# A reordered lead, and a state-space output that needs one table product instead of two

## The edit

- Lead, coefficients: the phase is brought into range by adding and subtracting 1.5 * 2^23 and clipping, in seven VectorE operations instead of eleven. GpSimd makes one table for y (cosine in the upper 64 rows, sine in the lower 64) and a matrix `merge` that adds the lower 64 state rows to the upper ones.
- Lead, loads: C's table is loaded directly behind B's, ahead of the coefficients, and both wait for the second row tile rather than the third; the second table of C is no longer loaded.
- Lead, order: norms of tile j are placed inside the statistics of tile j+1; the transposes alternate between two pairs of PSUM banks; the fourth tile's norm is applied on VectorE; the first product with D follows the second product with B; the variance of x1 is taken on ScalarE as squares of each residual quarter, with the mean known from the earlier norms; each x1 norm is applied half on ScalarE and half on VectorE.
- All passes: at the end of each own block a product with `merge` adds the state's parts in PSUM, VectorE multiplies the sum by the one table behind the carry copy, and each quarter of y takes one product.

```diff
+        g.tensor_tensor(merge[:, 0:64], id_f[:, 0:64], id_f[:, 64:128],
+                        ALU.add).then_inc(tabs_ok, 1)
...
+        g.tensor_scalar(ytab[:, :], cosraw[:, :], c_s1, None,
+                        ALU.mult).then_inc(coef_p, 1)
+        g.tensor_scalar(sintab[:, :], sinraw[:, :], c_s2, None,
+                        ALU.mult).then_inc(coef_p, 1)
+        g.wait_ge(coef_p, 26)
+        g.tensor_tensor(ytab[:, :], ytab[:, :], sintab[:, :],
+                        ALU.add).then_inc(tabs_ok, 1)
...
-        g.wait_ge(u_in[0], 16)
+        g.wait_ge(u_in[3], 16)
         g.dma_start(bt[:, :], d_in["bt"]).then_inc(b_in, 16)
+        g.dma_start(w1[:, :], d_in["ca"]).then_inc(c_in, 16)
         coefficients(g)
         g.wait_ge(u_in[1], 16)
-        g.dma_start(w1[:, :], d_in["ca"]).then_inc(c_in, 16)
-        g.dma_start(w2[:, :], d_in["cb"]).then_inc(c_in, 16)
...
+        def square_x(k, c):
+
+            s_.wait_ge(x_mean, k + 1)
+            if c < 3:
+                s_.wait_ge(y_hd, 3 * k + c + 1)
+            else:
+                s_.wait_ge(x1_ok, k + 1)
+            if 4 * k + c >= 2:
+                s_.wait_ge(x_sq, 4 * k + c - 1)
+            s_.activation(sqout[c % 2],
+                          ubuf[spill[k][0]][:, 512 * c:512 * c + 512],
+                          AF.Square, bias=nmx[k],
+                          accum_out=ssq[k][:, c:c + 1]).then_inc(x_sq, 1)
+
+        def lead_root_x(k):
+            s_.wait_ge(x_sq, 4 * (k + 1))
+            s_.activation(ssq[k], ssq[k], AF.Identity,
+                          accum_out=ssum[k]).then_inc(x_sum, 1)
+            s_.wait_ge(x_sum, k + 1)
+            s_.activation(sd_x[k], ssum[k], AF.Sqrt, bias=c_eps,
+                          scale=1.0 / D).then_inc(x_sd, 1)
+
+        def lead_apply_x(k):
+            s_.wait_ge(x_nm, k + 1)
+            s_.activation(lead_xn(k)[:, 0:1024],
+                          ubuf[spill[k][0]][:, 0:1024], AF.Identity,
+                          scale=rs_x[k], bias=nm_x[k]).then_inc(xn_ok, 1)
...
         evac_a(0, 0)
         sqrt_a(2)
+        evac_a(0, 1)
         apply_a(0, 2)
-        evac_a(0, 1)
         sqrt_a(3)
-        apply_a(0, 3)
         evac_a(0, 2)
         evac_a(0, 3)
         root_y(0)
+        for c in range(4):
+            square_x(0, c)
+        lead_root_x(0)
         root_y(1)
-        root_x(0)
-        apply_x(0)
+        lead_apply_x(0)
+        square_x(1, 0)
         evac_x(0, 0)
-        root_x(1)
-        apply_x(1)
+        for c in range(1, 4):
+            square_x(1, c)
+        lead_root_x(1)
+        lead_apply_x(1)
         evac_x(0, 1)
...
+                t.wait_ge(tabs_ok, 7)
             t.wait_ge(scan_ok, blk + 1)
+            if b % 2 == 1:
+                t.matmul(bu_bank(q)[:, 0:BLK], merge[:, :], zst[:, :],
+                         start=True, stop=True)
             t.matmul(bu_bank(q)[:, 511:512], rmat[:, :],
                      zst[:, BLK - 1:BLK], start=True,
                      stop=True).then_inc(carry_mm, 1)
...
             if qu == 0:
-                t.wait_ge(cs_ok, 2 * (own + 1))
+                t.wait_ge(cs_ok, own + 1)
...
             t.matmul(y_bank(q, k, qu), cz[own % 2][:, tk], w1[:, dq],
-                     start=(q >= 1), stop=False)
-            t.matmul(y_bank(q, k, qu), sz[own % 2][:, tk], w2[:, dq],
-                     start=False, stop=True).then_inc(y_mm, 1)
+                     start=(q >= 1), stop=True).then_inc(y_mm, 1)
...
-        transposes(0, 0, t1buf[0], a_app, 1)
-        transposes(0, 1, t1buf[1], a_app, 2)
+        lead_transposes_a(0)
+        lead_transposes_a(1)
         bu_product(0, 0)
-        transposes(0, 2, t1buf[0], a_app, 3)
-        transposes(0, 3, t1buf[1], a_app, 4)
-        skip_products(0)
+        lead_transposes_a(2)
+        lead_transposes_a(3)
         carry(0, 0)
         bu_product(0, 1)
+        skip_products(0)
         carry(0, 1)
         for qu in range(4):
             y_quarter(0, 0, qu)
         for qu in range(4):
             y_quarter(0, 1, qu)
         t.wait_ge(x1_ok, 1)
-        for k in range(NO[0]):
-            transposes(0, tj["x", k], xnbuf, xn_ok, k + 1, xt_bank)
+        lead_transposes_x(0)
+        lead_transposes_x(1)
...
+        v.tensor_scalar(ph_q[:, :], ph_p[:, :], 1.0 / TWO_PI, ROUND,
+                        ALU.mult, ALU.add).then_inc(coef, 1)
+        v.wait_ge(coef, 7)
+        v.tensor_scalar(ph_r[:, :], ph_q[:, :], -ROUND, -TWO_PI, ALU.add,
                         ALU.mult).then_inc(coef, 1)
-        v.wait_ge(coef, 7)
-        v.tensor_copy(ph_i, ph_q[:, :]).then_inc(coef, 1)
         v.wait_ge(coef, 8)
-        v.tensor_copy(ph_r[:, :], ph_i).then_inc(coef, 1)
+        v.tensor_tensor(ph_q[:, :], ph_r[:, :], ph_p[:, :],
+                        ALU.add).then_inc(coef, 1)
         v.wait_ge(coef, 9)
-        v.scalar_tensor_tensor(ph_p[:, :], ph_r[:, :], -TWO_PI, ph_p[:, :],
-                               ALU.mult, ALU.add).then_inc(coef, 1)
-        v.wait_ge(coef, 10)
-        v.tensor_scalar(ph_r[:, :], ph_p[:, :], PI, None,
-                        ALU.is_gt).then_inc(coef, 1)
-        v.wait_ge(coef, 11)
-        v.scalar_tensor_tensor(ph_p[:, :], ph_r[:, :], -TWO_PI, ph_p[:, :],
-                               ALU.mult, ALU.add).then_inc(coef, 1)
-        v.wait_ge(coef, 12)
-        v.tensor_scalar(ph_r[:, :], ph_p[:, :], -PI, None,
-                        ALU.is_lt).then_inc(coef, 1)
-        v.wait_ge(coef, 13)
-        v.scalar_tensor_tensor(ph_p[:, :], ph_r[:, :], TWO_PI, ph_p[:, :],
-                               ALU.mult, ALU.add).then_inc(phase_ok, 1)
+        v.tensor_scalar(ph_p[:, :], ph_q[:, :], PI, -PI, ALU.min,
+                        ALU.max).then_inc(phase_ok, 1)
...
-            if b % 2 == 1:
-                v.wait_ge(scan_ok, blk + 1)
-                go = OT[q] + 2 * (b // 2)
-                i = (go // 2) % 2
-                if go >= 4:
-                    v.wait_ge(y_mm, 4 * (go - 2))
-                v.tensor_tensor(cz[i][:, :], costab[:, :], zst[:, :],
-                                ALU.mult).then_inc(cs_ok, 1)
-                v.tensor_tensor(sz[i][:, :], sintab[:, :], zst[:, :],
-                                ALU.mult).then_inc(cs_ok, 1)
...
         def carry_copy(q, b):
             blk = blk0(q) + b
             v.wait_ge(carry_mm, blk + 1)
             v.tensor_copy(zinit, bu_bank(q)[:, 511:512]).then_inc(carry_ok,
                                                                   1)
+            if b % 2 == 1:
+                go = OT[q] + 2 * (b // 2)
+                if go >= 4:
+                    v.wait_ge(y_mm, 4 * (go - 2))
+                v.tensor_tensor(cz[(go // 2) % 2][:, :],
+                                bu_bank(q)[:, 0:BLK], ytab[:, :],
+                                ALU.mult).then_inc(cs_ok, 1)
...
+        def lead_residual(k, c):
+
+            ub = ubuf[spill[k][0]]
+            v.wait_ge(y_rs, k + 1)
+            v.wait_ge(a_app, front_of(k) + 1)
+            uc = ub[:, 512 * c:512 * c + 512]
+            v.scalar_tensor_tensor(
+                uc, y_bank(0, k, c), rs_y[k], uc, ALU.mult,
+                ALU.add).then_inc(y_hd if c < 3 else x1_ok, 1)
+
+        def lead_mean_x(k):
+
+            v.wait_ge(y_sh, k + 1)
+            v.tensor_tensor(nmx[k], shift[:, k:k + 1], mv_a[k][:, 0:1],
+                            ALU.subtract).then_inc(x_mean, 1)
+
+        def lead_norm_x(k):
+            v.wait_ge(x_sd, k + 1)
+            v.reciprocal(rs_x[k], sd_x[k]).then_inc(x_rs, 1)
+            v.wait_ge(x_rs, k + 1)
+            v.tensor_tensor(nm_x[k], nmx[k], rs_x[k],
+                            ALU.mult).then_inc(x_nm, 1)
+
+        def lead_apply_x(k):
+            v.wait_ge(x_nm, k + 1)
+            v.tensor_scalar(lead_xn(k)[:, 1024:2048],
+                            ubuf[spill[k][0]][:, 1024:2048], rs_x[k],
+                            nm_x[k], ALU.mult, ALU.add).then_inc(xn_dve, 1)
...
         stats_a(0, 0)
         stats_a(0, 1)
-        norm_a(0, 0)
         stats_a(0, 2)
-        norm_a(0, 1)
         evac_half_a(0)
         stats_a(0, 3)
-        norm_a(0, 2)
         evac_half_a(1)
         norm_a(0, 3)
+        lead_apply_a(3)
+        scan(0, 0)
         evac_half_a(2)
-        scan(0, 0)
         evac_half_a(3)
         carry_copy(0, 0)
         scan(0, 1)
         carry_copy(0, 1)
         stats_y(0, 0)
-        stats_y(0, 1)
+        lead_stats_y1(0)
         norm_y(0, 0)
-        residual(0, 0)
+        lead_mean_x(0)
+        for c in range(4):
+            lead_residual(0, c)
+        for c in range(1, 4):
+            lead_stats_y1(c)
+        lead_norm_x(0)
+        lead_apply_x(0)
         norm_y(0, 1)
-        stats_x(0, 0)
-        residual(0, 1)
-        norm_x(0, 0)
-        stats_x(0, 1)
+        lead_mean_x(1)
+        for c in range(4):
+            lead_residual(1, c)
         evac_half_x(0)
-        norm_x(0, 1)
+        lead_norm_x(1)
```

(137 more changed lines are left out.)

10 lines of the change are left out of this document (2 added, 8 removed).

## The computation

```python
def ssm(u, ...):                                  # u: (4, 4096, 2048)
    Lam_bar = exp(Lam * Delta)                    # 32 complex numbers
    B_bar = ((Lam_bar - 1) / Lam)[:, None] * (B_re + 1j * B_im)
    Bu = einsum('bld,nd->bln', u, B_bar)
    xs = scan(x_t = Lam_bar * x_(t-1) + Bu_t)     # along L
    return 2 * real(einsum('bln,dn->bld', xs, C_re + 1j * C_im)) + D * u

def ffn(x, ...):                                  # each weight is (wq - 128) * scale
    return linear_down(silu(linear_gate(x)) * linear_up(x))

x = x + layernorm(ssm(layernorm(x)))              # x1
x = x + layernorm(ffn(layernorm(x1)))
```

## Where the time went without the edit

| | before |
|---|---|
| time, median of 3 runs (lowest to highest) | 2009.49 us (2008.14 to 2010.57) |
| profiled execution, its own time | 2008.68 us |
| span of the slowest core (of all cores) | 2006.9 us (1989.2 to 2006.9) |
| mean granted TensorE clock, by core | 0.988 to 0.991 |
| TensorE busy, share of the span | 1918.8 us, 96% |
| VectorE / ScalarE / GpSimd busy | 699.8 / 299.9 / 428.2 us |
| TensorE's share of the chain that ended last | 86% |
| DMA's share of that chain | 8% |

### One profiled run, no edit

How to read it: one execution, slowest core, us unless ns; L and a number is a source line. 1 busy time by engine, 2 the same in 40 slices (tenths; PEclk the granted TensorE clock), 3 DMA queues, 4 the chain that set the end, 5 groups by cost and what they waited for, 6 DMA issues and landing times.

```text
span 2006.9 us, 27773 instructions; the slowest of 8 cores (1989.2 to 2006.9 us)
## 1 busy us (share of the span) xinstructions
PE 1918.8 (96%) x10592; PEld 1027.3 (51%) x10592; DVE 699.8 (35%) x1038; ACT 299.9 (15%) x335; POOL 428.2 (21%) x714
## 2 busy tenths in 40 slices
PE   3699999999999999999999999999999999999996
PEld 2588754444444444444444444444444444488852
DVE  5668233343541222344452122232231122231133
ACT  3443100221111000132111000032011000021101
POOL 5245310231321100133222100023121110032200
PEclk9799999999999999999999999999999999999998
DMA  7879976886577442699568543296467544199854
GB/s 203 291 272 324 397 281 217 268 224 189 186 259 256 153 149 87 230 277 230 167 201 301 183 167 145 87 326 182 139 205 258 184 162 167 60 375 392 282 224 164
DMA packets 149648, 444.89 MB, mean 222 GB/s; under 512 B 72592, under 2 KB 72592, under 8 KB 129424
## 3 DMA queue, kind: packets, MB, share of 16 engines
q0 software_dynamic: 74880, 342.39, 49.8%
q1 hardware_dynamic: 74640, 100.73, 17.7%
HBM read 225.76 MB, written 33.55 MB: 129 GB/s over the span
## 4 chain that ended last, share of the span: by engine, by line
PE 86%; DMA 8%; DVE 3%; issue 2%; ACT 1%; POOL 0%; DVEq 0%; SPq 0%; ACTq 0%; POOLq 0%
PE ps L1083 30%; PE ps L1041 27%; PE ps L1053 26%; DMA arena<-wg 6%; DMA arena<-u 1%; PE ps L925 1%; DVE arena L1177 1%; PE ps L955 1%; PE ps L957 1%; PE ps L904 1%; DVE arena L1260 0%; DVE arena L1303 0%; DVE arena L1284 0%; DVE arena L1191 0%; ACT arena L760 0%
## 5 line engine op out<-in xcount | busy, mean ns | idle before, releaser
L1041 PE MATMUL ps<-arena 128*128 128x512 bf16 (+1 forms) x3520 | 648.6, 338 | 17.6 <-DMA arena<-wg 16.4
L1053 PE MATMUL ps<-arena 128*128 128x512 bf16 (+1 forms) x3520 | 646.5, 337 | 3.3 <-ACT arena L876 1.5
L1083 PE MATMUL ps<-arena 128*128 128x512 bf16 x2816 | 608.6, 379 | 0.0
L1041 PEld LDWEIGHTS ps<-arena 128*128 128x128 bf16 x3520 | 344.3, 98 | 289.0 <-issue 25.8
L1053 PEld LDWEIGHTS ps<-arena 128*128 128x128 bf16 x3520 | 344.0, 98 | 270.7 <-issue 6.1
L1083 PEld LDWEIGHTS ps<-arena 128*128 128x128 bf16 x2816 | 275.5, 98 | 331.8
L1355 DVE SCALAR_TENSOR_TENSOR arena<-ps,arena 128x512 bf16<-128x512 f32 (+1 forms) x220 | 141.5, 643 | 717.3 <-PE ps L1053 715.1
L876 ACT ACTIVATE arena<-ps,arena 128x512 bf16<-128x512 f32 (+1 forms) x220 | 132.3, 601 | 1515.7 <-PE ps L1041 1512.3
L614 POOL DMA_DIRECT2D arena<-wg x220 | 124.3, 565 | 616.1 <-PE ps L1041 524.5
L1364 DVE TENSOR_SCALAR arena<-arena 128x5632 bf16<-128x5632 bf16 x76 | 123.8, 1629 | 318.9 <-DMA arena<-wd 318.6
L619 POOL DMA_DIRECT2D arena<-wu x220 | 124.4, 565 | 466.3 <-PE ps L1053 457.1
(11 more groups left out here) (115 smaller groups left out, 497.6 us busy)
## 6 DMA issues: line engine op xcount, KB each, us to landing
arena<-wg POOLq DMA_DIRECT2D x220, 512.0 KB, 5.1
arena<-wu POOLq DMA_DIRECT2D x220, 512.0 KB, 4.7
arena<-wd POOLq DMA_DIRECT2D x76, 1408.0 KB, 6.0
arena<-uprev SPq DMA_DIRECT2D x16, 1024.0 KB, 9.7
arena<-u SPq DMA_DIRECT2D x16, 1024.0 KB, 13.7
x1sp<-arena SPq DMA_DIRECT2D x16, 1024.0 KB, 4.8
arena<-x1sp SPq DMA_DIRECT2D x16, 1024.0 KB, 9.4
out<-arena SPq DMA_DIRECT2D x16, 1024.0 KB, 6.8
```

What stands on the lines that cost most here:

```text
L1041: mm = t.matmul(ffn_bank(p, 2 * hb)[:, 0:n_tok], wgb[b][:, kt * 128:(kt + 1) * 128], xnt[p % 2][:, kt * n_tok:(kt + 1) * n_tok], start=(kt ...
L1053: mm = t.matmul(ffn_bank(p, 2 * hb + 1)[:, 0:n_tok], wub[b][:, kt * 128:(kt + 1) * 128], xnt[p % 2][:, kt * n_tok:(kt + 1) * n_tok], start ...
L1083: mm = t.matmul(s2_bank_ap(p, dg, ti), Hbuf[:, hb * n_tok + ti * 128: hb * n_tok + (ti + 1) * 128], wdp[r][:, o * 512:(o + 1) * 512], star ...
```

## Measured

Run time stayed within half a per cent, down by 0.47%.

| | before | with the change |
|---|---|---|
| time, median | 2010.58 us | 2001.94 us |
| ratio, 95% interval | 1 | 0.9953 (0.9938 to 0.9969) |
| ratio of a second series, beside the experiments | 1 | 0.9945 (0.9919 to 0.9971) |
| span of the slowest core in the profiled execution (all cores) | 2006.9 us (1989.2 to 2006.9) | 2001.5 us (1981.0 to 2001.5) |
| mean span of the eight cores, over all executions compared | 2000.9 us | 1989.1 us (standard error 0.7) |

The kernel is faster by 0.47%, some 9 us, half of the 18 us forecast. Ratios and means leave out executions in which one die ran at a lowered clock.

A forecast was written before the change was run, and what follows sets the result against it. TensorE, busy for 96% of the span, was taken to bound the kernel past 70 us, with a VectorE and ScalarE chain before. Lead 9 us plus passes 9 us made 18 us: 1991 us, range 1982 to 2001 us.

The forecast's parts named there:

- The passes: Work behind the lead: second y product falls away, seven float32 merges come in; forecast to give 9 us.
- The lead: Stretch before the first gate product, a chain through VectorE and ScalarE; the gate was to start about 9 us earlier.
- the first scan was to wait for the tables: Lead: the first scan, at 35.59 us before, would wait for tables at about 30 us; 5 to 6 us gained.
- the way from the first statistics of y to the gate: Lead, 25.9 us before: deferring second-tile statistics and dropping two statistics of x1 saves about 5 us.
- the new merge and the halved products cancel: Lead, between scan and y: the merge adds about 1 us, halved y products give about that back.
- The 1 to 2 us set aside for loading C's table: Lead: loading C's table beside the last row tiles may cost 1 or 2 us.
- Net 9 us: Passes: 12 us saved by dropped y products less 3 us for seven merges.
- The 12 us: Passes: 56 second y matmuls behind the lead fall away, at a 0.216 us step, saving 12 us.
- The 3 us for the merges: Passes: seven float32 merges at an estimated 0.4 us each cost 3 us.
- The new chain: Passes: y waits for merge, carry copy and table product; counted only in the way to slower, not in the 18 us.
- The way to slower: Passes: 14 later tiles each hold TensorE some 2 us, 28 us lost against 18 gained, 2019 us; slower 0.03.

The follow-up runs named there:

- second series: The changed kernel, unaltered, measured once more beside the run with the merge kept but unused: ratio 0.9945, median 2001.04 us.

## Looking back

### Why the prediction was half right

**Main cause of the measured outcome.** The kernel became 0.47% faster because the lead ends earlier: the first gate product starts at 61.1 us instead of 69.6 us (mean of the cores). With the new lead alone, and the passes as before, the kernel took 0.9965 of the time before, 7 us of the 9 us gained. The passes, for which 9 us were forecast, added only 2 to 4 us, on the mean core 4.7 us.

**The lead: right in its steps, a little short in time.** The forecast was 9 us; the traces show the gate 8 to 8.5 us earlier, and the new lead alone is worth 7.1 us on the mean core (standard error 0.7). Where the difference went is not shown. Its inner steps held: the first scan was to wait for the tables at about 30 us and started at 30.70 us behind a 3.2 us wait for them; the way from the first statistics of y to the gate was to shrink by about 5 us and shrank by 4.4 us, from 25.9 to 21.4 us (41.14 to 62.57 us). Between the first scan and the first statistics of y the forecast had the new merge and the halved products cancel; this stretch grew by 0.6 and 1.2 us (mean of the cores, two series). The 1 to 2 us set aside for loading C's table beside the row tiles did not show: no VectorE wait in the lead was for a row tile. Two losses of about 1 us were not seen ahead; they are told at the end.

**The passes: wrong.** The step that failed was "Net 9 us": 12 us of dropped products less 3 us of merges, taken as time one for one because TensorE was busy for 96% of the span and so was held to bound everything past the lead. They gave 4.7 us on the mean core. The mean span of the eight cores, over all compared executions, gives the account (before 2000.9 us):

| step | forecast | TensorE steps | measured on the mean core |
|---|---|---|---|
| new lead alone | -9 us | | -7.1 us (to 1993.8; standard error 0.7) |
| second y products dropped in the passes | -12 us | -12.1 us | -8.7 us (to 1985.1; 1.2) |
| merges put in, result unused | +3 us | +3.0 us | +3.1 us (to 1988.2; 1.2) |
| y fed through the merge | 0 | 0 | +0.9 us (to 1989.1; 0.9) |
| sum | -18 us | | -11.8 us |

- The 12 us was mis-sized as a saving: it is worth 8.7 us. TensorE does bound these stages: with each y product done twice, which puts the 12.1 us back, the mean core took 9.1 us more. But TensorE also waits in them. A gate stage here is the gate and up products of one pass, which hold the SSM of the next; between the kernel with the new lead alone and one with neither second product nor merge in the passes, 12.1 us of work left four such stages and TensorE's waits in them rose from 15.5 to 18.8 us in the profiles, mean of the cores. The fourth, where TensorE waited for next to nothing, gave nearly the bare sum: 8 products fewer (1.7 us) took it from 311.2 to 310.0 us. Stages one and two, which wait for weights, statistics and transposes, gave 2.5 of their 6.9 us (190.2 and 322.5 us to 188.6 and 321.6 us, standard error 1.7). With the products done twice they took only some 3 us more as well.
- Waiting alone does not tell how much comes back, though: stage three waits for weights too (4.6 to 3.9 us in all), yet gave 4.2 us for its 3.5, and took 4.1 us more with the products twice. What sets it apart from the first two, if not the scatter of single executions (standard errors 1.1 and 1.5 us), is not shown.
- The 3 us for the merges was right as work: two float32 matmuls of 256 columns, 0.22 us each, where a bfloat16 one of 256 columns takes 0.109 us. The Trainium skill, page "FP8 and Floating Point Precision", section "TensorE Precision Notes", says that true FP32 takes four passes through the array; the trace agrees, 0.43 us for the pair being four times 0.109.
- The new chain was left at nothing in the passes. In SSM stages three to five the carry of the second block and the first quarter of y stand in the same half block, so TensorE waits some 0.9 us there for merge, copy and table product, 2.8 us in three stages. With y moved one block later the wait vanished from the trace, but the time stayed at 0.9952 of before (with the change 0.9953), so this wait is not shown to be what cost the gain.
- The metric is the slowest of eight cores, and the sum was made for a typical one. The mean core gained 11.8 us; the slowest stood 9.2 us above the mean before and 10.7 us with the change, 7.7 us in 7 executions with each y product done twice and the merges in place. In the profiled execution the slowest core waited 8.6 us for weights in the second gate stage, another core 0.6 us. Whether the wider spread belongs to the change or to chance in 12 executions was not settled.

**The way to slower** was to be y waiting some 2 us at each of 14 tiles, 28 us. The mechanism is there, but with 0.9 us in three places.

### What to carry to other kernels

Before work is taken off the busiest engine, sum that engine's waits in the stage concerned: where it also waits for weights or for another engine, part of what is removed can come back as waiting (here 3.3 of 12.1 us). A stage without waits shows the price of the work itself; how much of it a stage with waits passes on has to be measured: here two passed on about a third, and one all of it. If the time is that of the slowest of several cores, look at the spread of the cores, not at one; the mean of their spans also resolves differences that the slowest hides. A reduction moved onto TensorE is paid in TensorE steps too: here 3.0 us against 12.1 us dropped, measured as 3.1 against 8.7 us.

### What the runs showed of the hardware

**GpSimd stood still during a VectorE operation in the lead, on the path.** Timeline of core 0 with the change:

```profile
26.30 0.32 POOL L554 TENSOR_TENSOR arena<-arena 128x64 f32<-128x64 f32 x1
26.36 1.34 DVE L1378 TENSOR_SCALAR arena<-arena 128x2048 bf16<-128x2048 f32 x1 [0.24 <-DVE arena L1284]
26.59 1.90 POOL L556 TENSOR_SCALAR arena<-arena 128x256 f32<-128x256 f32 x1
28.48 0.92 POOL L558 TENSOR_SCALAR arena<-arena 128x256 f32<-128x256 f32 x1
```

The first of two equal GpSimd operations takes 1.90 us, the second 0.92 us; the first one's start falls into VectorE's new norm of the fourth tile. On core 5 the same happens to a smaller operation, 1.31 us where the next equal one takes 0.31 us. The first scan waits for these tables on all eight cores (1.2 to 3.2 us), so about 1 us of the lead was lost to moving that norm to VectorE. The Trainium skill, page "SBUF — State Buffer", section "SBUF: two separate sides", says that VectorE, when it runs in a two-port mode or reads two SBUF inputs, and GpSimd share one pair of ports under an exclusive lock, and that whichever starts second waits for the whole of the other's instruction. On core 0 the trace agrees, the long operation ending 0.79 us after VectorE's; which mode the norm ran in is not shown. On core 3 it agrees in part: the norm started 0.49 us before the end of a GpSimd operation and took 1.57 us, only 0.2 us longer than elsewhere.

**TensorE's clock was halved for some microseconds in the lead on some cores.** Busy time by stretch with the change (PE, PEld, DVE, ACT, POOL, granted clock, DMA share, GB/s), core 0:

```profile
34.00:38.00 4.00, 2.88 (x31) 2.48 (x29) 1.48 (x4) 0.00 (x0) 1.06 (x3) 1.00 1.13 415
```

and core 5:

```profile
34.00:38.00 4.00, 4.00 (x30) 3.04 (x28) 0.84 (x2) 0.00 (x0) 1.39 (x3) 0.58 1.13 414
```

On core 5 the granted clock is 0.58 in this stretch: TensorE fell to its lower level (1.2 GHz) for 3.4 us after it had waited twice for VectorE, 0.84 and 1.14 us. The second product with B then took 3.26 us, on core 0 at the full 2.4 GHz 1.91 us. In the first profile two cores had this and started the gate at 62.5 and 62.7 us, the other six at 59.6 to 61.3 us. In the second series five of eight had it. It does not occur in this stretch of the kernel before. The two waits alone do not decide it. On core 5 and, below it, on core 2, which waited longer and kept a granted clock of 1.00 from 34 to 38 us, they read:

```profile
32.12 0.35 PE L1033 MATMUL ps<-arena 128*128 128x1 f32 x2 [0.84 <-DVE arena L1300]
...
33.62 3.26 PE L1016 MATMUL ps<-arena 128*128 128x256 bf16 x16 [1.14 <-DVE arena L1306]
```

```profile
31.69 0.35 PE L1033 MATMUL ps<-arena 128*128 128x1 f32 x2 [1.67 <-DVE arena L1300]
...
33.19 1.91 PE L1016 MATMUL ps<-arena 128*128 128x256 bf16 x16 [1.14 <-DVE arena L1306]
```

What else tells these cores apart is not shown.
